# Moving the products of x into the adjacency loop of a one-core graph and transformer kernel

## The chip, the cores and the metric

One Trainium2 chip, one core. The metric is device time in microseconds (us) of one launch. The core has TensorE (PE: matmuls; PEld: its weight loads), VectorE (DVE), ScalarE (ACT), GpSimd (POOL) and SyncE (SP, which issues most DMAs). Each works through its own program in order; semaphores tie them together. A suffix q in the profile (PEq, DVEq, ACTq) means an engine's sequencer, which handles waits, registers and DMA issues.

## What is computed

1250 nodes of 512 features, 41250 edges (20000 random pairs in both directions, and a loop at each node, sorted by destination). The part that the change touches, cut from the reference (x is layer-normalised by the kernel ahead of it; a transformer layer follows behind it):

```python
edge_weight = sigmoid(edge_attr @ conf_w.T + conf_b)[:, 0]
deg = zeros(N).at[row].add(1.0)
deg_inv_sqrt = where(deg > 0, rsqrt(deg_safe), 0.0)
norm = deg_inv_sqrt[row] * deg_inv_sqrt[col] * edge_weight
out = zeros_like(x).at[col].add(x[row] * norm[:, None])
return out @ lin_w.T + lin_b
```

The kernel swaps the order: it makes y = dis * (x lin_w^T) once per node, gathers all edge weights into a dense adjacency matrix `adj_sum` (1250 x 1250, ten tiles of 125 rows), and multiplies the two. Everything that goes through TensorE in 16 bits is split into a high and a low half, and a product is three matmuls: high by high, high by low, low by high.

## The kernel before

Nodes lie in NT = 10 tiles of TP = 125 rows, edges in EC = 330 chunks of 125, and 66 groups (NG) of GC = 5 chunks. Three stages matter here.

**The front.** VectorE compares each edge's source node (its tile and its place within) with a ramp and so makes one-hot rows, in ten parts of 33 chunks: `source_hots` (L398; `lo_hot`, place within the tile), and once `half_hots` (`hi_hot`, the tile). TensorE multiplies the two chunk by chunk in `degrees(part)` and adds the node degrees up in one bank, DEG. VectorE also makes: `x_statistics` and `x_scales` of the five tiles of each half (mean, variance, inverse root with a step of refinement), `bounds` (lowest and highest destination of each group), `base_table` (where each group's window starts, how many passes the loop takes), `logits` and `weights` (edge weights in two halves). ScalarE zeroes most of `adj_sum`, makes the high half of the linear weights (`lin_high`), and GpSimd behind it the low half in two steps (L543, L544, then `w_split`). For each tile t of x: ScalarE normalises (`normalise`), TensorE turns it in four transposes (`x_turn`) into a bank, ScalarE reads the high half out (`xT_high`), VectorE the low half (`x_low`, `xT_low`), TensorE multiplies by the weights in 4 x 3 = 12 matmuls of 512 columns (`y_product`), and ScalarE copies the result to `xs` (`y_out`). There are two places for turned tiles (`x_turned[t % 2]`), two banks for turns and two for products, so a tile's turn waits for the low half of the one two ahead. TensorE's order, written out by hand, is: product of t, turn of t + 2, one part of degrees.

**Behind the degrees**, ScalarE and GpSimd compute `dis`, the inverse roots of the degrees (ScalarE's log and exp with a table load each). Then ScalarE scales each tile of y by `dis` (`y_scaled`, L1064) and copies its high half (L1066), and GpSimd subtracts for the low half (L577): ten of each. This runs while VectorE and TensorE are in the loop already.

**The adjacency loop.** For each chunk c VectorE makes a key (L1434): 125 x 230, one-hot rows over a window of 23 destinations by 10 source tiles, times the edge weight, in two 16-bit halves. TensorE multiplies `lo_hot` of the chunk by both halves (L708, two matmuls of 230 columns) and adds the group's five chunks up in one of two banks. When the keys of group g are made, VectorE adds the window of group g - 1 to `adj_sum` (L1426). Keys lie in a ring of ten. From group 12 (ACT_FROM) on, chunk 1 of each group gets its key from ScalarE in three instructions (`by_act`). The loop's count of passes is read at run time; one pass covers this data. Behind it, `summed` multiplies `adj_sum` by y and waits for all of y first.

Of the kernel before, what the change touches and what calls it, by code (L numbers as in the profile page):

```python
# [18 lines left out]
N, D, E = 1250, 512, 41250  # L19
# [20 lines left out]
ACT_FROM = 12  # L40
# [22 lines left out]
def build(nc, A, out):  # L63
    ctx = ExitStack()
    with ctx:
# [3 lines left out]
        def sem(name):  # L69
            return ctx.enter_context(nc.semaphore(name))  # L70
# [12 lines left out]
        def view(at, dt, *dims, parts=128):  # L83
            size = 2 if dt in (F16, BF16) else 4
            n = int(np.prod(dims)) * size
            n4 = (n + 3) // 4
            v = arena[0:parts, at // 4:at // 4 + n4]
            if dt != F32:
                v = v.bitcast(dt)
            v = v[:, 0:int(np.prod(dims))]  # L90
            if len(dims) == 2:
                v = v.rearrange("p (a b) -> p a b", b=dims[1])
            if len(dims) == 3:
                v = v.rearrange("p (a b c) -> p a b c", b=dims[1], c=dims[2])
            return v
# [34 lines left out]
        x_turned = [[view(OREG + 2048 * b + 1024 * i, F16, KD, TP) for i in range(2)] for b in range(2)]  # L130
# [117 lines left out]
        y_tmp, y_high, y_low = sem("y_tmp"), sem("y_high"), sem("y_low")  # L248
# [156 lines left out]

        def by_act(c):
            return c % GC == ACT_AT and c >= GC * ACT_FROM

# [4 lines left out]
        def _(sp):  # L413
# [85 lines left out]
        def _(pool):  # L499
# [75 lines left out]
            for t in range(NT):  # L575
                pool.wait_ge(y_high, t + 1)
                g.tensor_tensor(y_halves[:, t, 1, :], y_scaled[t % 2], y_halves[:, t, 0, :], ALU.subtract).then_inc(y_low, 1)  # L577
# [71 lines left out]
        def _(pe):  # L649
# [14 lines left out]
            def x_turn(t):  # L664
                pe.wait_ge(x_normal, t + 1)
                if t >= 2:
                    pe.wait_ge(xT_low, t - 1)
                for k in range(KD):
                    last = nc.tensor.transpose(PS[:, 2048 + 512 * (t % 2) + TP * k:2048 + 512 * (t % 2) + TP * (k + 1)],
                                               xs[:, t, 128 * k:128 * (k + 1)], ident[0:TP, 0:TP])  # L670
                last.then_inc(x_transposed, 1)

            def y_product(t):
                pe.wait_ge(xT_low, t + 1)
                if t >= 2:
                    pe.wait_ge(y_copied, t - 1)
                hi, lo = x_turned[t % 2]
                for k in range(KD):
                    for j, (x_, w_) in enumerate(((hi, WH[0]), (hi, WL[0]), (lo, WH[0]))):
                        last = mm_(PS[0:TP, O_BANK - 512 + 512 * (t % 2):O_BANK - 512 + 512 * (t % 2) + D], x_[:, k, :], w_[:, k, :],  # L680
                                   start=(k == 0 and j == 0), stop=(k == KD - 1 and j == 2))
                last.then_inc(y_done, 1)

            mm_(DEG, zeros[:, :], iota[:, 0:NT], start=True, stop=False)
            x_turn(0)
            x_turn(1)
# [3 lines left out]
            pe.wait_ge(w_split, 1)  # L690
            for t in range(NT):
# [9 lines left out]
            pe.sem_inc(hot_free, RING)  # L701
            pe.wait_ge(table_ready, 1)
# [92 lines left out]
            pe.wait_ge(y_low, NT)  # L795
# [205 lines left out]
        def _(act):  # L1001
# [16 lines left out]
            act.wait_ge(w_loaded, 16)  # L1018
            a_(WH[0], w_in, ACT.Copy, scale=WS).then_inc(lin_high, 1)
# [4 lines left out]
            def y_out(t):  # L1024
                act.wait_ge(y_done, t + 1)
                a_(xs[:, t, :], PS[0:TP, O_BANK - 512 + 512 * (t % 2):O_BANK - 512 + 512 * (t % 2) + D], ACT.Copy).then_inc(y_copied, 1)
# [7 lines left out]
            normalise(0)  # L1034
            normalise(1)
            for t in range(NT):
                act.wait_ge(x_transposed, t + 1)
                if t >= 2:
                    act.wait_ge(y_done, t - 1)
                a_(x_turned[t % 2][0], PS[:, 2048 + 512 * (t % 2):2048 + 512 * (t % 2) + KD * TP].rearrange("p (k n) -> p k n", n=TP),  # L1040
                   ACT.Copy).then_inc(xT_high, 1)
                if t == 0:
                    half_root(1)
                if t + 2 == HALVES[1][0]:
                    act.wait_ge(x_scale, 2)
                if t + 2 < NT:
                    normalise(t + 2)
                if t >= 1:
                    y_out(t - 1)
# [3 lines left out]
            y_out(NT - 1)  # L1053
# [7 lines left out]
            for t in range(NT):  # L1061
                if t >= 2:
                    act.wait_ge(y_low, t - 1)
                a_(y_scaled[t % 2], xs[:, t, :], ACT.Identity, scale=dis[:, t:t + 1]).then_inc(y_tmp, 1)  # L1064
                act.wait_ge(y_tmp, t + 1)
                a_(y_halves[:, t, 0, :], y_scaled[t % 2], ACT.Copy).then_inc(y_high, 1)  # L1066

# [3 lines left out]
            with act.Fori(0, edges, EC) as e0:  # L1071
                act.wait_ge(moved, e0 + 1)
                seen = 0
                for c in range(EC):
                    if by_act(c):
# [7 lines left out]
                        a_(key[:, :, 0], distance[i], ACT.Relu, scale=w_neg[:, 1, g:g + 1],  # L1083
                           bias=w_act[:, 1, g:g + 1]).then_inc(act_key_made, 5 if c >= GC * (ACT_FROM + 1) else c + 1)
                act.sem_inc(act_key_made, EC - seen)
                act.sem_inc(distances, EC - seen)
# [164 lines left out]
        def _(dve):  # L1251
# [121 lines left out]
            def x_low(t):  # L1373
                dve.wait_ge(xT_high, t + 1)
                hi, lo = x_turned[t % 2]
                v.scalar_tensor_tensor(lo, PS[:, 2048 + 512 * (t % 2):2048 + 512 * (t % 2) + KD * TP].rearrange("p (k n) -> p k n", n=TP),
                                       1.0, hi, ALU.mult, ALU.subtract).then_inc(xT_low, 1)
# [363 lines left out]
```

## Time and profile before

| | us |
|---|---|
| time, median of 3 runs (1596.19 to 1597.0) | 1596.84 |
| the profiled execution, its time | 1596.45 |
| its span on the core | 1594.6 |
| TensorE busy | 1458.7 (91%) |
| VectorE busy | 1080.2 (68%) |
| ScalarE busy | 801.0 (50%) |
| GpSimd busy | 402.1 (25%) |

The span is cut by the profile into views: the chain of waits (the chain of work that ended last, followed back from the end), groups of instructions by line (busy time, mean ns, and what ended the idle time ahead of them), the timeline (instructions in order of time, neighbours of the same kind merged), and windows (busy time of each engine in a stretch, with the granted TensorE clock as a share of 2.4 GHz). "Busy" of the whole span says little here: TensorE's 91% is an average over stages with different limits, and the two that the change touches end at about 200 us.

### The profile page before, as it was taken

To read this page: it belongs to the slowest core of one execution; us is meant where nothing else is said; L and a number is where in the kernel's file an instruction comes from. 1 tells how busy PE (TensorE), PEld (TensorE's weight loads), DVE (VectorE), ACT (ScalarE), POOL (GpSimd) and SP (SyncE) were. 2 spreads that over 40 slices of the span, in tenths; PEclk is the share of its full clock that TensorE was granted. 3 is DMA by queue.
4 is the path that set the end of the run, shared out by engine and by line. 5 is a ranking of instruction groups with operands and counts; after the bars stand their busy time and mean duration, and the time that the engine had idled before them with its cause. 6 is when DMAs were issued, how large, how long until landed. Compare 5 with 4: busy or idle time off the path is not lost.

```text
span 1594.6 us, 37706 instructions
## 1 busy us (share of the span) xinstructions
PE 1458.7 (91%) x15322; PEld 889.4 (56%) x15322; DVE 1080.2 (68%) x1612; ACT 801.0 (50%) x1099; POOL 402.1 (25%) x233
## 2 busy tenths in 40 slices
PE   3978899699999999899999989999999997699898
PEld 3756657454556556554555655446566554455565
DVE  6699965565989887453777849569889875555100
ACT  4369833222877878312576751247878880321000
POOL 2030031250121212540011243501211226585000
PEclk9989999799999999999999999999999998799999
DMA  4000041220000000110000000310000002301000
GB/s 123 1 1 2 2 117 58 79 80 1 2 2 2 2 2 2 50 64 1 1 3 2 2 28 27 91 34 2 2 2 2 2 2 78 92 27 53 13 26 26
DMA packets 12668, 44.20 MB, mean 28 GB/s; under 512 B 3740, under 2 KB 3990, under 8 KB 9205
## 3 DMA queue, kind: packets, MB, share of 16 engines
q1 hardware_dynamic: 11207, 39.47, 8.3%
q10 hardware_dynamic: 1308, 2.56, 0.7%
q8 instruction: 112, 1.84, 0.5%
q14 instruction: 41, 0.34, 0.1%
HBM read 34.35 MB, written 7.68 MB: 26 GB/s over the span
## 4 chain that ended last, share of the span: by engine, by line
PE 68%; DVE 14%; issue 9%; ACT 4%; PEld 2%; DMA 1%; POOL 1%; DVEq 1%; ACTq 0%; SPq 0%; POOLq 0%
PE PS L727 20%; PE PS L760 8%; PE PS L853 8%; PE PS L870 7%; PE PS L742 5%; DVE arena L1434 4%; PE PS L929 4%; PE PS L772 4%; DVE arena L1579 3%; PE PS L933 3%; PE PS L931 3%; ACT arena L1183 2%; PE PS L855 2%; DVE arena L1569 1%; POOL arena L572 1%
## 5 line engine op out<-in xcount | busy, mean ns | idle before, releaser
L1579 DVE TENSOR_REDUCE arena<-PS 128x2 f32<-128x1024 f32 (+7 forms) x316 | 313.2, 998 | 32.5 <-PE PS L870 25.2
L727 PE MATMUL PS<-arena 128*128 128x512 f16 (+1 forms) x1728 | 315.5, 345 | 20.6 <-DVE arena L1540 9.2
L1174 ACT ACTIVATE arena<-PS 128x1024 f32<-128x1024 f32 (+4 forms) x324 | 266.7, 823 | 113.0 <-PE PS L855 82.3
L572 POOL TENSOR_TENSOR arena<-arena 128x708 f16<-128x708 f32 (+9 forms) x81 | 136.6, 1686 | 682.2 <-ACT arena L1183 682.2
L1569 DVE TENSOR_TENSOR arena<-arena 128x708 f16<-128x708 f32 (+7 forms) x243 | 239.7, 987 | 61.4 <-ACT arena L1183 58.8
L1183 ACT ACTIVATE arena<-arena 128x1024 f16<-128x1024 f32 (+4 forms) x324 | 275.4, 851 | 0.0
L727 PEld LDWEIGHTS PS<-arena 128*128 x1728 | 170.3, 99 | 165.4 <-issue 30.9
L929 PEld LDWEIGHTS PS<-arena 128*128 128x128 f16 (+1 forms) x2040 | 183.3, 97 | 122.1 <-issue 90.6
L929 PE MATMUL PS<-arena 128*128 128x65 f16 (+1 forms) x2040 | 220.7, 195 | 24.9 <-DVE arena L1614 13.8
L853 PE MATMUL PS<-arena 64*128 64x354 f16 (+8 forms) x1944 | 218.4, 330 | 2.3 <-ACT arena L1191 2.1
L931 PE MATMUL PS<-arena 128*128 128x64 f16 (+1 forms) x2040 | 218.3, 192 | 0.0
L933 PE MATMUL PS<-arena 128*128 128x65 f16 (+1 forms) x2040 | 217.7, 193 | 0.0
L870 PE MATMUL PS<-arena 64*128 64x512 f16 (+7 forms) x1896 | 211.4, 332 | 4.8 <-DVE arena L1579 4.2
L933 PEld LDWEIGHTS PS<-arena 128*128 128x128 f16 (+1 forms) x2040 | 187.4, 97 | 0.0
L931 PEld LDWEIGHTS PS<-arena 128*128 128x128 f16 (+1 forms) x2040 | 187.2, 98 | 0.0
L1464 DVE TENSOR_SCALAR arena<-arena 128x1250 f32 x48 | 74.0, 1542 | 125.7 <-ACT arena L1141 125.4
L760 PE MATMUL PS<-arena 128*125 128x512 f16 x600 | 134.9, 389 | 6.0 <-DVE arena L1466 4.4
L870 PEld LDWEIGHTS PS<-arena 64*128 64x128 f16 (+1 forms) x1896 | 88.3, 97 | 84.0 <-DVE arena L1579 11.0
L760 PEld LDWEIGHTS PS<-arena 128*125 x600 | 84.0, 140 | 56.8 <-issue 11.3
L708 PE MATMUL PS<-arena 125*125 125x230 f16 x660 | 94.4, 283 | 18.1 <-DVE arena L1434 18.0
L855 PE MATMUL PS<-arena,ones_b 64*128 64x354 bf16 (+8 forms) x648 | 106.6, 325 | 0.0
L1434 DVE TENSOR_SCALAR arena<-iota,arena 125x230 f32<-125x230 f16 x276 | 100.7, 445 | 6.1 <-issue 6.1
(216 smaller groups left out, 1638.8 us busy)
## 6 DMA issues: line engine op xcount, KB each, us to landing
arena<-x_spill SPq DMA_DIRECT2D x2, 2240.0 KB
arena<-in_tm_w SPq DMA_DIRECT2D x4, 1024.0 KB, 4.8
arena<-in_up_w SPq DMA_DIRECT2D x4, 1024.0 KB, 4.9
arena<-in_dn_w SPq DMA_DIRECT2D x4, 1024.0 KB, 4.9
x_spill<-arena SPq DMA_DIRECT2D x4, 896.0 KB
arena<-in_cr_w SPq DMA_DIRECT2D x3, 1024.0 KB, 4.8
out<-arena SPq DMA_DIRECT2D x10, 250.0 KB
arena<-in_x ACTq DMA_DIRECT2D x2, 1120.0 KB
```

Of the source, the lines that this page charges most:

```text
L727: last = mm_(PS[:, b * ACC + s:b * ACC + e], w[:, k, ds(m * 128, 128)], v[:, k, s:e], start=(k == 0 and i == 0), stop=(k == KD - 1 and i = ...
L760: last = mm_(PS[0:TP, b * ACC:b * ACC + D], v[:, u * KD + k, ds(i * TP, TP)], w[:, k, :], start=(u == 0 and k == 0 and j == 0), stop=(u == ...
L853: mm_(acc[h], k2[k_][head_rows(h), p, keys], q2[q_][head_rows(h), p, s:e], start=(i == 0), stop=False)
L870: last = mm_(acc[h], q2[q_][head_rows(h), p, queries], k2[k_][head_rows(h), p, s:e], start=(n_ == 0), stop=(n_ == 2 and not diag))
L929: mm_(out_, p_hi[u % 3][0:rows_, h, cols], v_one[0:rows_, kt, head, 0:HD + 1], start=(kt == 0 and j == 0), stop=False, skip_group_check=True)
L931: mm_(out_[:, 0:HD], p_hi[u % 3][0:rows_, h, cols], v_low[0:rows_, kt, head, :], start=False, stop=False, skip_group_check=True)
L933: last = mm_(out_, p_lo[u % 3][0:rows_, h, cols], v_one[0:rows_, kt, head, 0:HD + 1], start=False, stop=end, skip_group_check=True)
L1174: a_(e32[u % 3][0:rows_, :, 0:e - s], PS[0:rows_, at:at + 1024].rearrange("p (h c) -> p h c", h=2)[:, :, 0:e - s], ACT.Exp).then_inc(S["ex ...
L1183: a_(p_hi[u % 3][0:rows_, :, 0:e - s], e32[u % 3][0:rows_, :, 0:e - s], ACT.Copy).then_inc(S["hi"], 1)
L1434: v.tensor_scalar(key_both[:, c % RING, :], iota[:, :], krel[:, c:c + 1], w_both[:, c:c + 1], ALU.is_equal, ALU.mult).then_inc(key_made, 2 ...
L1569: v.tensor_tensor(p_lo[u % 3][0:rows_, :, 0:e - s], e32[u % 3][0:rows_, :, 0:e - s], p_hi[u % 3][0:rows_, :, 0:e - s], ALU.subtract).then_ ...
L1579: v.tensor_reduce(part_max[g % 2][0:rows_, :, t - CHUNKS[c][0], r], PS[0:rows_, at0:at0 + 1024].rearrange("p (h c) -> p h c", h=2)[:, :, 0 ...
```

## The change

- `y_product` leaves the front and is cut into single matmuls: 120 of them are put into the loop's program on TensorE, two per group from group 1 on, behind chunks 1 and 3 (`y_matmul`). ScalarE reads a finished tile of y in ten groups (8, 14, ... 62; `y_read_in`), scaled by `dis` straight from the bank, and copies the high half; GpSimd's subtraction follows in a loop of its own. In those groups ScalarE makes no key.
- ScalarE's keys start at group 5, not 12.
- Each of the ten turned tiles gets a place of its own (`places`), and turns go through four banks; some places are laid over edge data and over the weights' staging buffer, so ScalarE waits for `bounds_ready`, `logit_ready` and `w_split` ahead of tiles 4, 5 and 6. Three tiles are normalised ahead, not two.
- ScalarE makes the high half of the linear weights behind tile 4, not first of all; their load goes behind three other loads on SP's queue.
- TensorE's front holds turns and degrees alone, in a new order. VectorE's order in the front is new as well: bounds, half_hots and a part of one-hots stand ahead of x's statistics, and parts alternate with low halves.

```diff
-ACT_FROM = 12
+ACT_FROM = 5
+XT_BANKS = [2048, 2560, 3072, 3584]
+Y_STEP = EC // NT
+Y_EVERY = 6
+Y_READ = 8
...
+        def y_read_in(g):
+            t, r = divmod(g - Y_READ, Y_EVERY)
+            return t if r == 0 and 0 <= t < NT else None
...
-            return c % GC == ACT_AT and c >= GC * ACT_FROM
+            return c % GC == ACT_AT and c >= GC * ACT_FROM and y_read_in(c // GC) is None
+        def y_matmul(c):
+            g, r = divmod(c, GC)
+            q = 2 * (g - 1) + (r == 3)
+            return (q // 12, q % 12 // 3, q % 3) if r in (1, 3) and g >= 1 and q < 12 * NT else None
...
-            load(LIN, A["lin_w"])
             sp.dma_start(attr, A["attr_t"]).then_inc(attr_in, 16)
             sp.dma_start(confw[:, :], A["conf"].broadcast_to([TP, 4])).then_inc(conf_in, 16)
             sp.dma_start(dst_i, A["dst_t"]).then_inc(dst_in, 16)
+            load(LIN, A["lin_w"])
...
+            with pool.Fori(0, edges, EC) as e0:
+                for t in range(NT):
+                    pool.wait_ge(y_high, e0 + Y_STEP * (t + 1))
+                    g.tensor_tensor(y_halves[:, t, 1, :], y_scaled[t % 2], y_halves[:, t, 0, :], ALU.subtract).then_inc(y_low, Y_STEP)
...
+            pool.sem_inc(y_all, 1)
...
             pe.wait_ge(hi_ready, 1)
             degrees(0)
             degrees(1)
+            degrees(2)
+            for t in range(3):
+                x_turn(t)
+            degrees(3)
+            x_turn(3)
+            x_turn(4)
+            degrees(4)
+            x_turn(5)
+            x_turn(6)
+            for part in range(5, 8):
+                degrees(part)
+                x_turn(part + 2)
+            degrees(8)
+            degrees(9)
+            mm_(DEG, zeros[:, :], iota[:, 0:NT], start=False, stop=True).then_inc(deg_done, 1)
+            pe.sem_inc(hot_free, RING)
+            pe.wait_ge(xT_low, NT)
             pe.wait_ge(w_split, 1)
-            for t in range(NT):
-                y_product(t)
-                if t + 2 < NT:
-                    x_turn(t + 2)
-                if t + 2 < HOT_PARTS and t < 3:
-                    degrees(t + 2)
-                if 4 <= t < HOT_PARTS - 1:
-                    degrees(t + 1)
...
                     last.then_inc(hot_free, 1)
+                    if y_matmul(c) is not None:
+                        y_product(e0, *y_matmul(c))
...
+            def y_out(e0, t):
+                act.wait_ge(y_done, e0 + Y_STEP * (t + 1))
+                act.wait_ge(y_low, e0 + Y_STEP * (t + 1))
+                a_(y_scaled[t % 2], PS[0:TP, XT_BANKS[2 + t % 2]:XT_BANKS[2 + t % 2] + D], ACT.Identity,
+                   scale=dis[:, t:t + 1]).then_inc(y_copied, Y_STEP)
+                act.wait_ge(y_copied, e0 + Y_STEP * (t + 3))
+                a_(y_halves[:, t, 0, :], y_scaled[t % 2], ACT.Copy).then_inc(y_high, Y_STEP)
...
+            x_after = {4: (bounds_ready, 1), 5: (logit_ready, 1), 6: (w_split, 1)}
+            for t in range(3):
+                normalise(t)
             for t in range(NT):
                 act.wait_ge(x_transposed, t + 1)
+                if t in x_after:
+                    act.wait_ge(*x_after[t])
...
+                if t == 4:
+                    act.wait_ge(w_loaded, 16)
+                    a_(WH[0], w_in, ACT.Copy, scale=WS).then_inc(lin_high, 1)
...
-            x_statistics(0)
             bounds()
-            x_scales(0)
             half_hots()
             source_hots(v, 1)
+            x_statistics(0)
+            source_hots(v, 2)
+            x_scales(0)
+            source_hots(v, 3)
             x_low(0)
             x_statistics(1)
             x_low(1)
+            logits()
+            x_low(2)
             x_scales(1)
-            source_hots(v, 2)
-            x_low(2)
-            source_hots(v, 3)
+            source_hots(v, 4)
+            x_low(3)
+            x_low(4)
             base_table()
-            x_low(3)
-            logits()
-            source_hots(v, 4)
...
-            for t in range(4, NT):
-                x_low(t)
-                if t + 1 < HOT_PARTS:
-                    source_hots(v, t + 1)
-                if t == 7:
+            for part in range(5, HOT_PARTS):
+                source_hots(v, part)
+                x_low(part)
+                if part == 7:
                     weights()
```

## Rows read from the trace of the kernel before

**Rows 1.** Chain of waits, first 330 us: start us, length us, what.
```profile
80.11 1.69 PEld PS L662 x28
...
83.21 0.88 DVE arena L1434 x3
```

**Rows 2.** Groups by line, 0 to 140 us: count, busy us, mean ns, idle.
```profile
L680 PE MATMUL PS<-arena 128*125 128x512 f16 x120 | 32.0, 422 | 0.0
...
L577 POOL TENSOR_TENSOR arena<-arena 125x512 f16<-125x512 f32 x10 | 11.7, 1174 | 2.4 <-ACT arena L1066 2.0
```

**Rows 3.** Timeline of the front, VectorE and ScalarE: start us, length us, instructions.
```profile
9.56 2.32 DVE L401 TENSOR_TENSOR arena<-arena,iota 125x4158 f16<-125x4158 f16 x1
...
17.84 3.07 DVE L1359 BATCH_NORM_STATS2 stat<-arena 125x6 f32<-125x512 f32 x5 [5.95 <-DMA arena<-in_x]
...
21.76 0.79 DVE L1279 TENSOR_REDUCE dmm<-arena 66x1 f32<-66x625 int32 x1
...
24.28 1.87 DVE L1284 TENSOR_TENSOR arena<-arena,iota 125x3300 f16<-125x3300 f16 x1
...
26.07 2.32 DVE L401 TENSOR_TENSOR arena<-arena,iota 125x4158 f16<-125x4158 f16 x1
...
28.30 0.67 DVE L1376 SCALAR_TENSOR_TENSOR arena<-PS,arena 128x500 f16<-128x500 f32 x1
28.89 3.05 DVE L1359 BATCH_NORM_STATS2 stat<-arena 125x6 f32<-125x512 f32 x5
...
32.87 0.21 ACT L1012 ACTIVATE rstd<-rstd 125x5 f32<-125x5 f32 x1 [5.88 <-DVE rstd L1365]
...
42.32 0.21 DVE L1298 COPY bases_f<-PS 1x66 f32<-1x66 f32 x1
...
47.05 2.32 DVE L401 TENSOR_TENSOR arena<-arena,iota 125x4158 f16<-125x4158 f16 x1
...
63.52 0.68 DVE L1376 SCALAR_TENSOR_TENSOR arena<-PS,arena 128x500 f16<-128x500 f32 x1 [2.05 <-ACT arena L1040]
...
69.41 0.33 DVE L1398 TENSOR_SCALAR arena<-arena 125x330 f32<-125x330 f32 x1
...
71.53 0.68 DVE L1376 SCALAR_TENSOR_TENSOR arena<-PS,arena 128x500 f16<-128x500 f32 x1 [0.20 <-ACT arena L1040]
```

**Rows 4.** Timeline of the front, TensorE's matmuls.
```profile
25.27 1.93 PE L669 MATMUL PS<-ident,arena 125*128 125x125 f32 x8 [0.70 <-ACT arena L1022]
...
26.99 7.15 PE L662 MATMUL PS<-arena 125*125 125x10 f16 x66
...
51.80 5.36 PE L680 MATMUL PS<-arena 128*125 128x512 f16 x12
...
62.66 2.78 PE L680 MATMUL PS<-arena 128*125 128x512 f16 x12
```

**Rows 5.** Timeline of the front, GpSimd's weight split.
```profile
15.57 1.90 POOL L543 TENSOR_SCALAR arena<-arena 128x2048 f32<-128x2048 f32 x1 [10.40 <-ACT arena L1019]
...
17.56 4.06 POOL L544 TENSOR_TENSOR arena<-arena 128x2048 f16<-128x2048 f32 x1
```

**Rows 6.** Windows: stretch, its us, busy of each engine, granted clock, DMA.
```profile
52.00:54.00 2.00, 2.00 (x6) 1.02 (x6) 0.30 (x1) 0.00 (x0) 0.00 (x0) 0.50 0.00 0
...
112.00:190.00 78.00, 68.07 (x505) 49.80 (x505) 78.00 (x254) 75.87 (x152) 0.00 (x0) 1.00 0.01 2
```

**Rows 7.** Timeline of the loop: loads, keys, one y scaling, the last addition.
```profile
84.62 2.06 PEld L708 LDWEIGHTS PS<-arena 125*125 125x125 f16 x20
...
90.25 0.72 ACT L1064 ACTIVATE arena<-arena,dis 125x512 f32<-125x512 f32 x1 [1.71 <-POOLq L558]
...
92.18 4.85 DVE L1434 TENSOR_SCALAR arena<-iota,arena 125x230 f32<-125x230 f16 x5
...
132.11 1.33 DVE L1434 TENSOR_SCALAR arena<-iota,arena 125x230 f32<-125x230 f16 x4
...
197.35 0.40 DVE L1426 SCALAR_TENSOR_TENSOR arena<-PS,arena 125x230 f32 x1 [0.40 <-PE PS L708]
```

More of the change, by code:

```diff
@@ L129, in build @@
         y_halves = view(WSL + UNIT, F16, NT, 2, D, parts=TP)
-        x_turned = [[view(OREG + 2048 * b + 1024 * i, F16, KD, TP) for i in range(2)] for b in range(2)]
+        places = [OREG, OREG + 2048, WSL + UNIT + ROW, WSL + UNIT + ROW + 2048, R1 + 51200, R1 + 56576] + [WST + 2048 * i for i in range(4)]
+        x_turned = [[view(at + 1024 * i, F16, KD, TP) for i in range(2)] for at in places]
         y_scaled = [view(OREG + 4096 + 2048 * i, F32, D, parts=TP) for i in range(2)]
@@ L247, in build @@
             sem(s) for s in ("x_normal", "x_transposed", "xT_high", "xT_low", "y_done", "y_copied"))
-        y_tmp, y_high, y_low = sem("y_tmp"), sem("y_high"), sem("y_low")
+        y_high, y_low, y_all = sem("y_high"), sem("y_low"), sem("y_all")
         key_made, hot_free, added, moved, adj_done = (sem(s) for s in ("key_made", "hot_free", "added", "moved", "adj_done"))
@@ L573, in attention @@
                                         p_hi[u % 3][0:rows_, :, 0:e - s], ALU.subtract).then_inc(S["lo_pool"], 1)
-            for t in range(NT):
-                pool.wait_ge(y_high, t + 1)
-                g.tensor_tensor(y_halves[:, t, 1, :], y_scaled[t % 2], y_halves[:, t, 0, :], ALU.subtract).then_inc(y_low, 1)
+            pool.sem_inc(y_low, 2 * Y_STEP)
+            pool.wait_ge(table_ready, 1)
+            edges = pool.value_load(passes[0:1, 0:1], min_val=EC, max_val=EC * ((N - 1) // WIN + 1))
+            with pool.Fori(0, edges, EC) as e0:
+                for t in range(NT):
+                    pool.wait_ge(y_high, e0 + Y_STEP * (t + 1))
+                    g.tensor_tensor(y_halves[:, t, 1, :], y_scaled[t % 2], y_halves[:, t, 0, :], ALU.subtract).then_inc(y_low, Y_STEP)
+                pool.wait_ge(y_low, e0 + (EC + 2 * Y_STEP))
+            pool.sem_inc(y_all, 1)
             pool.wait_ge(linb_in, 16)
@@ L665, in x_turn, with y_product @@
                 pe.wait_ge(x_normal, t + 1)
-                if t >= 2:
-                    pe.wait_ge(xT_low, t - 1)
+                if t >= 4:
+                    pe.wait_ge(xT_low, t - 3)
                 for k in range(KD):
-                    last = nc.tensor.transpose(PS[:, 2048 + 512 * (t % 2) + TP * k:2048 + 512 * (t % 2) + TP * (k + 1)],
+                    last = nc.tensor.transpose(PS[:, XT_BANKS[t % 4] + TP * k:XT_BANKS[t % 4] + TP * (k + 1)],
                                                xs[:, t, 128 * k:128 * (k + 1)], ident[0:TP, 0:TP])
                 last.then_inc(x_transposed, 1)
[L673 to L682, printed above, removed]
+            def y_product(e0, t, k, j):
+                if (k, j) == (0, 0):
+                    pe.wait_ge(y_copied, e0 + Y_STEP * (t + 1))
+                x_, w_ = ((0, WH[0]), (0, WL[0]), (1, WH[0]))[j]
+                last = mm_(PS[0:TP, XT_BANKS[2 + t % 2]:XT_BANKS[2 + t % 2] + D], x_turned[t][x_][:, k, :], w_[:, k, :],
+                           start=(k == 0 and j == 0), stop=(k == KD - 1 and j == 2))
+                if (k, j) == (KD - 1, 2):
+                    last.then_inc(y_done, Y_STEP)
             mm_(DEG, zeros[:, :], iota[:, 0:NT], start=True, stop=False)
-            x_turn(0)
-            x_turn(1)
             pe.wait_ge(hi_ready, 1)
@@ L689, in _ @@
             degrees(1)
-            pe.wait_ge(w_split, 1)
-            for t in range(NT):
-                y_product(t)
-                if t + 2 < NT:
-                    x_turn(t + 2)
-                if t + 2 < HOT_PARTS and t < 3:
-                    degrees(t + 2)
-                if 4 <= t < HOT_PARTS - 1:
-                    degrees(t + 1)
+            degrees(2)
[12 more added lines that the diff above has]
+            degrees(9)
             mm_(DEG, zeros[:, :], iota[:, 0:NT], start=False, stop=True).then_inc(deg_done, 1)
             pe.sem_inc(hot_free, RING)
+            pe.wait_ge(xT_low, NT)
+            pe.wait_ge(w_split, 1)
             pe.wait_ge(table_ready, 1)
@@ L793, in turned_tiles @@
                     last.then_inc(zT_done, 1)
-            pe.wait_ge(y_low, NT)
+            pe.wait_ge(y_all, 1)
             for j in range(7):
@@ L1052, in _ @@
                     a_(ew, ew, ACT.Sigmoid, bias=confw[:, 3:4]).then_inc(ew_ready, 1)
-            y_out(NT - 1)
+            act.sem_inc(y_copied, 2 * Y_STEP)
             act.wait_ge(deg_done, 1)
@@ L1060, in _ @@
             act.wait_ge(dis_ready, 1)
[L1061 to L1066, printed above, removed]
             act.wait_ge(table_ready, 1)
@@ L1072, in _ @@
                 act.wait_ge(moved, e0 + 1)
-                seen = 0
+                seen = made = 0
                 for c in range(EC):
+                    if c % GC == ACT_AT and y_read_in(c // GC) is not None:
+                        y_out(e0, y_read_in(c // GC))
                     if by_act(c):
@@ L1083, in _ @@
                         a_(key[:, :, 0], distance[i], ACT.Relu, scale=w_neg[:, 1, g:g + 1],
-                           bias=w_act[:, 1, g:g + 1]).then_inc(act_key_made, 5 if c >= GC * (ACT_FROM + 1) else c + 1)
+                           bias=w_act[:, 1, g:g + 1]).then_inc(act_key_made, c + 1 - made)
+                        made = c + 1
                 act.sem_inc(act_key_made, EC - seen)
@@ L1374, in x_low @@
                 dve.wait_ge(xT_high, t + 1)
-                hi, lo = x_turned[t % 2]
-                v.scalar_tensor_tensor(lo, PS[:, 2048 + 512 * (t % 2):2048 + 512 * (t % 2) + KD * TP].rearrange("p (k n) -> p k n", n=TP),
+                hi, lo = x_turned[t]
+                v.scalar_tensor_tensor(lo, PS[:, XT_BANKS[t % 4]:XT_BANKS[t % 4] + KD * TP].rearrange("p (k n) -> p k n", n=TP),
                                        1.0, hi, ALU.mult, ALU.subtract).then_inc(xT_low, 1)
-            x_statistics(0)
             bounds()
-            x_scales(0)
             half_hots()
             source_hots(v, 1)
+            x_statistics(0)
+            source_hots(v, 2)
+            x_scales(0)
+            source_hots(v, 3)
             x_low(0)
```

21 lines of the change are left out of this document (5 added, 16 removed).

## The prediction

> **What bounds the kernel now.** The change touches two stages, the front (up to the first key) and the adjacency loop, so I read them apart. The chain of waits comes first: it leaves the front through the one-hot products of `degrees` on TensorE (28 of the last 33 are named, 1.69 us, 0.060 us each) and enters the loop at 83.21, when VectorE makes the first key [rows 1]. What fills TensorE ahead of that is in the groups by line: 120 products of x with the weights, 32.0 us of busy time [rows 2]. VectorE waits there: its low half of a turned tile at 63.52 stood idle 2.05 us until ScalarE had read the tile, which TensorE had turned late [rows 3]. So the front belongs to TensorE, and VectorE has slack in it. The loop is the other way round: from 112 to 190 VectorE is busy 78.00 of 78.00 us, TensorE 68.07, ScalarE 75.87 [rows 6]. Those 254 VectorE instructions are five per group (four keys, one addition): 78.00 x 5 / 254 = 1.54 us per group, 66 groups. Taking the products from the first stage to the second is right only if TensorE has room in 1.54 us.
>
> **The front after the change, on VectorE's clock.** I add up VectorE's new order with start-to-start steps of the old one [rows 3]. A part of one-hots (26.07 to 28.30) is 2.23; a low half (28.30 to 28.89) 0.59; bounds with one x_scales (21.76 to 24.28) 2.52, of which two reductions of 0.79, overlapping a little, are 1.43 and the scales 1.09; half_hots (24.28 to 26.07) 1.79; x_statistics (28.89 to ScalarE's root at 32.87) 3.98; base_table, one low half and logits together (42.32 to 47.05) 4.73; weights (69.41 to 71.53, a wait included) 2.1.
> Part 0 starts at 9.56, so it ends at 11.8. Bounds 1.43, half_hots 1.79 and part 1 fill what was 5.95 us of waiting for x, up to 17.3; x lands at 17.84 as before. (Its queue is ScalarE's; on SP's the linear weights now go behind three smaller loads. A shift of x by 1 us either way moves all by as much, and is in the range. The weights' load, 12 us before, has until about 41.) Then x_statistics to 21.8, part 2, scales and part 3 to 27.4. The first low half needs a turn, which TensorE now does behind degrees(2).
> Here the first unknown enters: TensorE's pace without the products. At 26.99, ahead of every product, 66 one-hot products took 7.15 us, 0.108 each; the last parts ran at 0.060 [rows 1, 4]. Twelve big products took 5.36 us at 51.80, where the granted clock was 0.50 (the 1.2 GHz level), and 2.78 at 62.66 [rows 4, 6]. I read the pace at 26.99 as that of the lower level too. A part is then 2.0 or 3.57 us, and a turn (two in 1.93 at 25.27) up to 0.96.
> At the low pace degrees(2) runs 24.0 to 27.6, the turn and ScalarE's read end at 29.2, and x_low(0) at 29.8 (28.89 before). To it I add x_statistics 3.98, three low halves 1.8, the 4.73, scales 1.09 and part 4 2.23: 43.6. What is left is parts 5 to 9 with a low half each, 5 x 2.82 = 14.1, and weights 2.1: 59.8, if nothing interferes.
>
> **The weight split under the one-hots** interferes. GpSimd's two steps for the linear weights, 1.90 and 4.06 us, ran at 15.57 to 21.6 beside statistics [rows 5]. Now ScalarE makes the high part only behind tile 4's read (about 41), so GpSimd works from 43 to 49, against parts 5 and 6, and ScalarE's read of tile 6 waits for it, then x_low(6) on VectorE, then parts 7 to 9 queued behind that. The trace of before has no part of one-hots beside such a step. The nearest row is in the loop: five keys that GpSimd's subtractions overlap took 4.85 us, where four alone take 1.33 [rows 7]. Ends: nothing (all of it falls into waits) to 5.96; I take 5, as keys and one-hots are both queued without a gap. Part 6 is then ready at 43.6 + 2.82 + 2.23 + 5 = 53.7, and VectorE is done at 64.8.
> TensorE at the low pace still has four parts and two turns from 53.7: 4 x 3.57 + 2 x 0.96 = 16.2, so 69.9. At the high pace it ends 2.0 behind part 9 (64.2): 66.2. The first key came 1.1 us behind the last one-hot product before, with products between; I take it at that product's end, and 1.1 as the upper end. Between 66.2 and 69.9 I take 69.5, since the only row without products ahead of it is at the low pace. **The loop starts 83.2 - 69.5 = 13.7 us earlier.**
> The Trainium skill says in "TensorE: Matmul & The Clock Gate" (Part 1) that activity lifts the throttle, so that sustained work ends at 2.4 GHz; by that alone the start would be 66.2 and the time 3.3 us less than my sum. The 7.15 us of uninterrupted one-hot products at half pace speak against it, and the third rival below is that case.
>
> **The loop after the change.** VectorE's keys: ScalarE now takes groups 5 to 65 less the ten in which it reads y, 51, against 54 from group 12 on. Three keys go back to VectorE at 1.33 / 4 = 0.33 [rows 7]: +1.0. In its ten groups ScalarE scales y (0.72 at 90.25 [rows 7]) and copies it, two instructions that fit in 1.54.
> GpSimd's ten subtractions, 11.7 us [rows 2], stay ten and stay in the loop, but stand alone, six groups apart. Before, 66 groups with 276 keys would take (1.54 with four keys, 0.33 for one more) 66 x 1.54 + 12 x 0.33 = 105.6; the loop took 114.5 (83.21 to the end of the last addition, 197.75 [rows 1, 7]), so they cost about 9. Alone, each could block a key for its whole 1.17 or hide under an addition: 7 to 11.7. I take 10, +0.9.
> TensorE: ten loads in 1.03 us when keys are waiting (20 in 2.06 [rows 7]), and two big products at 2.78 / 12 = 0.23 [rows 4]: 1.03 + 0.46 = 1.49 of 1.54. It fits by 0.05, at 2.4 GHz alone. From an idle front the first two groups may run at the lower level, 0.45 a product [rows 4]; a group of slack hides most, +0.5 (0 to 3).
> Covered: tiles turned ahead need no wait, as each has its own place; the wait of product t for y of t-2 is released five groups (7.7 us) early; GpSimd's last subtraction ends three groups ahead of the end, so `y_all` holds nobody; ScalarE comes from the degrees' chain to its first key in group 5, 9 us into the loop, where before it was through to the first scaling by `dis` (90.25) 7.0 us behind the first key. Uncovered, each would cost its excess only. The stages behind the loop are the same instructions; their clock may differ by 1 us or so.
> **Sum**, against the profiled execution of 1596.45 us (span 1594.6; 0.4 under the median of 1596.84): -13.7 + 1.0 + 0.9 + 0.5 = -11.3, **1585.1**.
>
> **Rivals.**
> Forecast, as summed: 1580 to 1590, chance 0.60.
> (1) The locks are full: GpSimd's 5.96 and 11.7 are lost entirely, +1.0 and +1.7 over my values: 1587.8 alone, with 1.1 for the late first key 1588.9, and if TensorE's 1.49 turns out as 1.60 in fifty groups, +3: 1592. Chance 0.14. For it: 4.85 us for five keys. Against it: 9 of 11.7 before. The Trainium skill, "SBUF — State Buffer" (section "SBUF: two separate sides"), calls the pair that VectorE and GpSimd share an exclusive lock held for the whole instruction, which is this case; by it the time would be 1587.8.
> (2) The front does not shorten: x_low(6) behind the split, or x's landing, becomes the front's bound and eats ten us more. 1595 to 1597, chance 0.04. Against it: all of VectorE's work adds up to 60 us of 83.
> (3) TensorE is at the high pace in the front and the split falls into waits: start 64 to 66, 1578 to 1581. Chance 0.17.
> (4) Slower: TensorE becomes the loop's bound, because it enters from a thin front and stays at 1.2 GHz. A group is then 10 x 0.19 (230 columns at 1.2 GHz) + 2 x 0.45 = 2.8 us against 1.54. Nine such groups (1.26 each) give the 11.3 back; 33 of them give 1585 + 42 = 1627. For it: the granted 0.50 of 52 to 54 stood in a stretch in which TensorE was busy 2.00 of 2.00 us [rows 6]. Against: from 112 to 190 the granted clock was 1.00 with less work per group. Chance 0.05.
> About 0.2% (3.2 us) is what a measurement of this kernel can tell from no change. Faster by more holds the forecast, (1) and (3): 0.91; within it (2): 0.04; slower (4): 0.05. The range leaves out (4), (2) and the tips: 1577 to 1592.5.
>
> **What would show it.** In the trace of after: the first key between 66 and 70 (step one); one-hots of parts 5 or 6 at over 4 us beside GpSimd's weight split (step two); the last `degrees` at 0.108 or 0.060 (step three); keys of 1.2 to 1.4 us at ten isolated places; VectorE still without idle time at 1.54 a group, with TensorE at 1.5. Wrong it would be if VectorE waits for TensorE inside the loop, if the front's end is ScalarE's, or if the loop is longer than 118 us.

## The result, and the profile after

| | before | after |
|---|---|---|
| median of the runs, us | 1596.51 (1593.40 to 1597.00) | 1585.43 (1585.05 to 1586.66) |
| the profiled execution, us | 1596.45, span 1594.6 | 1586.66, span 1584.8 |
| first key on VectorE, at us | 83.21 | 70.47 |
| last addition of the loop ends, at us | 197.75 | 186.84 |
| loop, first key to that end, us | 114.54 | 116.37 |
| from there to the end of the span, us | 1396.85 | 1397.96 |

The ratio is 0.9936 (95% interval 0.9919 to 0.9953); the forecast was 1585.1 us. The profiled execution won 9.8 us: 12.74 in the front, 1.83 given back in the loop, 1.11 behind it. The last is no more than the scatter of that stretch: in this execution and the eight runs below it took 1396.2 to 1400.7 us.

**The front.** The timeline of VectorE in the kernel after; L406 makes one-hots, L1385 statistics, L1402 the low half of a turned tile, L1336 the end of the window table, L1460 keys. It answers to [rows 3].

```profile
17.22 3.05 DVE L1385 BATCH_NORM_STATS2 stat<-arena 125x6 f32<-125x512 f32 x5
...
28.72 0.68 DVE L1402 SCALAR_TENSOR_TENSOR arena<-PS,arena 128x500 f16<-128x500 f32 x1 [1.99 <-ACT arena L1069]
...
42.43 2.08 DVE L1336 TENSOR_TENSOR arena<-arena 125x330 f32<-125x330 f32 x1
44.55 6.06 DVE L406 TENSOR_TENSOR arena<-arena,iota 125x4158 f16<-125x4158 f16 x1
50.53 0.66 DVE L1402 SCALAR_TENSOR_TENSOR arena<-PS,arena 128x500 f16<-128x500 f32 x1
51.12 2.31 DVE L406 TENSOR_TENSOR arena<-arena,iota 125x4158 f16<-125x4158 f16 x1
...
64.64 0.68 DVE L1402 SCALAR_TENSOR_TENSOR arena<-PS,arena 128x500 f16<-128x500 f32 x1 [0.93 <-ACT arena L1069]
70.47 3.18 DVE L1460 TENSOR_SCALAR arena<-iota,arena 125x230 f32<-125x230 f16 x10 [5.15 <-issue]
```

VectorE no longer waits for x ahead of its statistics (5.95 us before). Part 5 of the one-hots takes 6.06 us where part 6 takes 2.31. VectorE is through at 65.3 and then idle for 5.15 us: as before, the front's end is not its own. The timeline of GpSimd shows what lay beside 42.43 to 50.53, the weight split of [rows 5] in its new place:

```profile
42.20 1.97 POOL L559 TENSOR_SCALAR arena<-arena 128x2048 f32<-128x2048 f32 x1 [37.01 <-ACT arena L1079]
44.25 4.18 POOL L560 TENSOR_TENSOR arena<-arena 128x2048 f16<-128x2048 f32 x1
```

The timeline of TensorE's matmuls names the end; L684 is `degrees` (33 products of 10 columns are a part), L691 turns, L722 the product that closes the degrees. It answers to [rows 4].

```profile
15.12 7.20 PE L684 MATMUL PS<-arena 125*125 125x10 f16 x66 [0.53 <-DVE arena L1310]
...
50.66 3.68 PE L684 MATMUL PS<-arena 125*125 125x10 f16 x33 [5.91 <-DVE arena L406]
54.20 1.07 PE L691 MATMUL PS<-ident,arena 125*128 125x125 f32 x4
55.07 3.63 PE L684 MATMUL PS<-arena 125*125 125x10 f16 x33
...
63.78 7.15 PE L684 MATMUL PS<-arena 125*125 125x10 f16 x66
70.78 0.25 PE L722 MATMUL PS<-iota,zeros 125*125 125x10 f16 x1
```

TensorE waits 5.91 us for the slow part 5, and from 50.66 it has no gap. Its one-hot products run at 0.108 us from the first to the last; those of 0.060 at the end of the degrees before [rows 1] are gone. VectorE's first key starts 0.3 us ahead of the closing product (70.47, 70.78): it waits for a semaphore that TensorE's program sets behind that product, and did not have to wait for the product's end. TensorE itself goes on into the loop without a gap.

**The loop.** Groups by line, 70 to 187 us (L1460 keys, L1452 additions, L733 the loop's own matmuls, L699 the products that moved in, L597 GpSimd's subtractions):

```profile
L733 PE MATMUL PS<-arena 125*125 125x230 f16 x660 | 100.1, 279 | 6.5 <-DVE arena L1460 5.8
L1460 DVE TENSOR_SCALAR arena<-iota,arena 125x230 f32<-125x230 f16 x279 | 99.7, 418 | 5.1 <-issue 5.1
...
L699 PE MATMUL PS<-arena 128*125 128x512 f16 x120 | 46.0, 384 | 0.0
...
L1452 DVE SCALAR_TENSOR_TENSOR arena<-PS,arena 125x230 f32 x66 | 25.4, 385 | 1.1 <-PE PS L733 1.1
...
L597 POOL TENSOR_TENSOR arena<-arena 125x512 f16<-125x512 f32 x10 | 12.4, 1240 | 91.3 <-ACT arena L1054 91.3
```

These answer to [rows 2]: the products that moved still have 120 matmuls (0.38 us each, some of it overlapped), the subtractions take 12.4 us instead of 11.7. VectorE waits for TensorE 1.1 us in 66 additions. The timeline of the loop, to be read beside [rows 7], has one of these waits, an undisturbed group of five keys, and one of the ten groups with a subtraction beside it:

```profile
75.98 0.40 DVE L1452 SCALAR_TENSOR_TENSOR arena<-PS,arena 125x230 f32 x1 [0.49 <-PE PS L733]
76.30 1.63 DVE L1460 TENSOR_SCALAR arena<-iota,arena 125x230 f32<-125x230 f16 x5
77.84 0.39 DVE L1452 SCALAR_TENSOR_TENSOR arena<-PS,arena 125x230 f32 x1
...
126.23 2.47 DVE L1460 TENSOR_SCALAR arena<-iota,arena 125x230 f32<-125x230 f16 x5
...
126.70 1.24 POOL L597 TENSOR_TENSOR arena<-arena 125x512 f16<-125x512 f32 x1 [9.16 <-ACT arena L1054]
...
128.62 0.39 DVE L1452 SCALAR_TENSOR_TENSOR arena<-PS,arena 125x230 f32 x1
```

From the first of the five keys to the addition behind them are 2.39 us (126.23 to 128.62) against 1.54 (76.30 to 77.84): a subtraction of 1.24 us costs 0.85. And the windows of the kernel after (stretch, its us, busy of PE, PEld, DVE, ACT, POOL, granted clock, DMA share, GB/s), which answer to [rows 6]:

```profile
50.00:70.00 20.00, 19.34 (x170) 19.34 (x171) 14.29 (x17) 1.76 (x3) 0.00 (x0) 1.00 0.01 2
...
112.00:182.00 70.00, 65.33 (x478) 51.18 (x477) 70.00 (x209) 59.94 (x114) 8.68 (x7) 1.00 0.01 2
...
182.00:184.00 2.00, 2.00 (x13) 2.00 (x12) 2.00 (x7) 1.47 (x3) 0.00 (x0) 0.50 0.00 0
```

VectorE bounds the loop as before (70.00 of 70.00). Note the first line: the granted clock reads 1.00 over one-hot products that run at 0.108 us. The last line is near the loop's end, where the granted clock fell to 0.50.

### The profile page after: what moved, and what is told of

It reads as the page before. It is cut to its first block, busy times and chain, and to the rows that moved or that the text cites. A ratio compares the mean times of both kernels' runs of the same rounds, so it can differ in the third digit from the quotient of the medians.

```text
span 1584.8 us, 37729 instructions
## 1 busy us (share of the span) xinstructions
PE 1457.9 (92%) x15322; PEld 904.8 (57%) x15322; DVE 1086.8 (69%) x1615; ACT 792.3 (50%) x1080; POOL 403.1 (25%) x233
## 4 chain that ended last, share of the span: by engine, by line
PE 71%; DVE 14%; issue 7%; ACT 5%; POOL 1%; DVEq 1%; DMA 0%; ACTq 0%; POOLq 0%
PE PS L754 18%; PE PS L787 8%; PE PS L880 8%; PE PS L897 7%; PE PS L769 5%; PE PS L956 4%; PE PS L799 4%; PE PS L733 4%; DVE arena L1605 3%; PE PS L960 3%; PE PS L958 3%; ACT arena L1209 2%; PE PS L882 2%; DVE arena L1595 1%; PE PS L684 1%
## 5 line engine op out<-in xcount | busy, mean ns | idle before, releaser
L1490 DVE TENSOR_SCALAR arena<-arena 128x1250 f32 x48 | 68.6, 1430 | 127.0 <-ACT arena L1167 126.8
L733 PE MATMUL PS<-arena 125*125 125x230 f16 x660 | 100.1, 279 | 6.5 <-DVE arena L1460 5.8
L1460 DVE TENSOR_SCALAR arena<-iota,arena 125x230 f32<-125x230 f16 x279 | 99.7, 418 | 5.1 <-issue 5.1
```

## The experiments

Two questions stood: what the front's new end hangs on (GpSimd's lock, TensorE's pace, or VectorE's order), and what the loop pays for the products. Each run is read by its own first key and loop, as e2, e3, e5 and e6 are one execution each; the runs of the kernel before beside them had medians of 1597.58 (e1 to e4) and 1595.19 us (e5 to e8).

### e1: the weights' low half on VectorE, in one step

```diff
-            link(g.tensor_scalar(w_in, w_in, WS, 1.0, ALU.mult, ALU.mult))
-            link(g.tensor_tensor(WL[0], w_in, WH[0], ALU.subtract))
...
                 source_hots(v, part)
+                if part == 5:
+                    dve.wait_ge(lin_high, 1)
+                    link(v.scalar_tensor_tensor(WL[0], w_in, WS, WH[0], ALU.mult, ALU.subtract))
```

> VectorE makes the low half of the linear weights in one step behind part 5 of the one-hots; GpSimd's two steps (1.97 and 4.18 us in the trace of after) are gone from the front. Theory, the lock in the front costs 5.3 us of path (part 5 of the one-hots took 6.06 us for 2.32, the step ahead of it 2.08 for 0.51) and TensorE's last five parts shift with part 5: first key at 65.2 for 70.47, time 1580.2. Rival, the split falls into waits and the low pace of TensorE sets the end anyway: first key at 70 to 70.5, time 1585.4.

Measured: 1582.46 us (1581.87 to 1583.51), ratio 0.9906 (0.9889 to 0.9922), first key 67.02, loop 115.76. Timelines of VectorE, then of TensorE:

```profile
43.81 2.33 DVE L406 TENSOR_TENSOR arena<-arena,iota 125x4158 f16<-125x4158 f16 x1
46.05 2.29 DVE L1430 SCALAR_TENSOR_TENSOR arena<-arena 128x2048 f16<-128x2048 f32 x1
...
67.02 3.19 DVE L1458 TENSOR_SCALAR arena<-iota,arena 125x230 f32<-125x230 f16 x10 [4.65 <-issue]
```

```profile
46.19 3.68 PE L677 MATMUL PS<-arena 125*125 125x10 f16 x33 [0.59 <-DVE arena L406]
...
51.56 3.68 PE L677 MATMUL PS<-arena 125*125 125x10 f16 x33 [0.75 <-DVE arena L406]
```

Part 5 takes 2.33 instead of 6.06 us, so its length was GpSimd's doing. The first key comes 3.45 us earlier, not the 5.3 that the lock took: statistics began 0.85 later in this run (18.07), and VectorE's own step of 2.29 us stands ahead of part 6, for which TensorE waits 0.75. VectorE is through at 62.4, and the end is still TensorE's.

### e2: products of 504 columns between the parts, to raise TensorE's clock

```diff
+            def warm(n):
+                for i in range(n):
+                    mm_(PS[0:TP, 512:512 + 4 * HOT], lo_hot[:, i, 0:TP], lo_hot[:, 0:4, :]..., start=True, stop=True)
...
             x_turn(6)
+            warm(14)
...
                 x_turn(part + 2)
+                warm(2)
             degrees(8)
+            warm(2)
```

> 22 extra products of 504 columns whose result nobody reads: 14 where TensorE stands idle ahead of part 5, and two behind each of parts 5 to 8. Theory, TensorE ends the front late only because it is at its lower clock: from part 5 on the one-hot products take 0.062 for 0.108 us each, a part 2.0 for 3.6, first key at 65.5 although work was added, time 1580.5. Rival, a one-hot product has its 0.108 us from something else (loads, or the keys' data), or the lower level is back at once: parts stay at 3.6, first key at 71 to 73, time 1586 to 1588.

Measured: 1585.44 us, first key 71.12, loop 115.40. TensorE's timeline (L707 the added products, L684 parts of degrees), and below it the windows of the same kernel:

```profile
44.52 4.38 PE L707 MATMUL PS<-arena 125*125 125x504 f16 x14
50.63 2.09 PE L684 MATMUL PS<-arena 125*125 125x10 f16 x33 [1.74 <-DVE arena L406]
...
53.46 3.38 PE L684 MATMUL PS<-arena 125*125 125x10 f16 x33
...
58.41 3.63 PE L684 MATMUL PS<-arena 125*125 125x10 f16 x33
```

```profile
50.00:53.00 3.00, 2.37 (x37) 2.37 (x38) 3.00 (x3) 0.00 (x0) 0.00 (x0) 1.00 0.02 5
53.00:58.00 5.00, 5.00 (x43) 4.54 (x42) 4.93 (x7) 0.78 (x2) 0.00 (x0) 0.58 0.00 0
58.00:70.00 12.00, 12.00 (x96) 11.05 (x95) 6.27 (x8) 0.98 (x2) 0.00 (x0) 0.50 0.01 1
```

Behind the fourteen products one part ran in 2.09 us: the pace of 0.108 is that of the clock's lower level, and the two paces of a part are 2.0 and 3.6. But the granted clock then fell to 0.50 while parts, turns and two products after each turn ran without a gap, and all further parts took 3.4 to 3.6. The clock can be raised in the front, but this did not keep it up, and the added work cost 0.65 us more than the one fast part gave. The time is that of after because the loop was 1.0 us shorter: its second addition did not wait for TensorE.

### e3: every product of x twice in the loop

```diff
                         y_product(e0, *y_matmul(c))
+                    if y_matmul(c) is not None:
+                        t, k, j = y_matmul(c)
+                        mm_(PS[0:TP, XT_BANKS[0]:XT_BANKS[0] + D], x_turned[t][0][:, k, :], WH[0][:, k, :], start=True, stop=True)
```

> Each product of x in the loop is followed by one more whose result nobody reads, 120 more of 512 columns. Theory, TensorE's group of 1.49 us fits by 0.05 under VectorE's 1.54: with four products a group it is 1.03 + 0.92 = 1.95, and ten cycles of six groups take 11.7 us where VectorE needs 10.4, so the loop is 13 us longer, VectorE waits in it for TensorE, time 1598. Rival, TensorE has far more room than that (loads and products overlap fully): loop within 2 us of 116.4, time 1585 to 1587.

Measured: 1598.96 us, first key 70.80, loop 128.43, 12.1 longer than after. The additions' group by line and one window:

```profile
L1455 DVE SCALAR_TENSOR_TENSOR arena<-PS,arena 125x230 f32 x66 | 26.1, 395 | 10.0 <-PE PS L733 9.9
```

```profile
112.00:190.00 78.00, 78.00 (x570) 63.97 (x569) 72.64 (x212) 62.10 (x115) 8.47 (x7) 1.00 0.01 2
```

Now TensorE bounds the loop (78.00 of 78.00) and the additions wait 9.9 us for it. With ten matmuls of the loop and four products a group, the 570 of this window are 1.92 us a group; less two products of 0.23 that is about 1.46 us, an estimate near the 1.49 by which the change was said to fit into 1.54. One pair of products is hidden, a second is not.

### e4 and e7: y's low half on VectorE, straight from the bank

e4 has this edit alone; e7 has it with e1's. GpSimd's loop goes, ScalarE writes the high half in one step, and VectorE follows behind the addition of the next group:

```diff
-                a_(y_scaled[t % 2], PS[...], ACT.Identity, scale=dis[:, t:t + 1]).then_inc(y_copied, Y_STEP)
-                a_(y_halves[:, t, 0, :], y_scaled[t % 2], ACT.Copy).then_inc(y_high, Y_STEP)
+                a_(y_halves[:, t, 0, :], PS[...], ACT.Identity, scale=dis[:, t:t + 1]).then_inc(y_high, Y_STEP)
...
                         add_window(g - 1)
+                    if g and y_read_in(g - 1) is not None:
+                        t = y_read_in(g - 1)
+                        dve.wait_ge(y_high, e0 + Y_STEP * (t + 1))
+                        v.scalar_tensor_tensor(y_halves[:, t, 1, :], PS[...], dis[:, t:t + 1], y_halves[:, t, 0, :], ALU.mult, ALU.subtract)
```

> In the loop VectorE makes the low half of y straight from the bank, and ScalarE the high half in one step; GpSimd's ten subtractions (1.24 us each) are gone. Theory, each of these blocks VectorE's keys for about 0.85 us (five keys 2.47 us for 1.62), and VectorE's own step costs 0.62: the loop is 2.3 us shorter, 114.1, time 1583.1, and no key takes over 0.5 us. Rival, the blocked time lies in waits that VectorE would have anyway: the ten steps come on top, loop 6 us longer, 1591.5.

Measured for e4: 1592.27 us (1590.93 to 1593.78), ratio 0.9967 (0.9954 to 0.9979). VectorE's timeline shows why it is slower than after:

```profile
77.25 3.18 DVE L1448 TENSOR_SCALAR arena<-iota,arena 125x230 f32<-125x230 f16 x10 [11.60 <-POOLq L576]
```

My edit had put VectorE's wait for `dis` ahead of the loop, so all keys stood behind GpSimd's last step for `dis` (76.48): 6.8 us of a new wait, with a first key at 77.25 instead of 70.47. The loop itself took 114.05. e7 has that wait inside the loop, ahead of the first use.

> Both of GpSimd's subtractions go to VectorE: the low half of the linear weights as in the first experiment, the low half of y as in the fourth, but with the wait for the inverse roots put at the first such step in the loop, not ahead of the loop. Theory, the locks cost what the two runs showed: first key at 67.0, loop 114.1 for 116.4, time 1585.4 - 3.0 - 2.3 = 1580.1. Rival, the loop of the fourth experiment was short only because it started late, when all chains were through: loop 116, time 1582.

Measured for e7: 1580.28 us (1579.99 to 1581.27), ratio 0.9902 (0.9884 to 0.9920), first key 66.34, loop 113.53, 2.8 shorter than after. Its timeline in the loop:

```profile
124.09 0.82 DVE L1454 SCALAR_TENSOR_TENSOR arena<-PS,dis,arena 125x512 f16<-125x512 f32 x1
124.75 1.40 DVE L1445 TENSOR_SCALAR arena<-iota,arena 125x230 f32<-125x230 f16 x4
```

Ten steps of 0.66 on VectorE (6.6) stand for ten of GpSimd's that cost 0.85 each (8.5). That makes 1.9 of the 2.8. The other 0.9 lies at the loop's two ends, where VectorE waited for TensorE in after and did not here; the moved steps do not touch these groups, so this part is not shown to be theirs. By the ratio to the runs beside them e7 and e1 (0.9906) are not apart: the gain is read from the loops, in which each of the ten steps is 0.66 long and each of the ten losses 0.85. A subtraction moved off VectorE for relief had cost VectorE more than doing it.

### e5: ScalarE's keys from group 12 again

```diff
-ACT_FROM = 5
+ACT_FROM = 12
```

> One constant undone: ScalarE's keys begin at group 12, not 5; VectorE makes the six keys of groups 5, 6, 7, 9, 10 and 11 itself. Theory, VectorE alone sets the loop's pace: loop 6 x 0.31 = 1.9 us longer, 118.3 for 116.4, time 1587.3. Rival, TensorE's cold start sets the pace of the first groups, so that the earlier keys gain nothing: loop 116.4, time 1585.4.

Measured: 1585.93 us, first key 70.64, loop 117.26, 0.9 longer than after. That looks like a middle between the two, but the timeline of VectorE tells them apart. It has the second addition, which in after waited 0.49 us at 75.98:

```profile
75.60 0.40 DVE L1452 SCALAR_TENSOR_TENSOR arena<-PS,arena 125x230 f32 x1
```

Each of the six edited groups takes 1.85 us instead of 1.54, so the six more keys on VectorE (285 instead of 279) cost 6 x 0.31 = 1.9 us, as the theory had it. Against them stand 0.6 us less in the loop's second group and 0.4 us less in its last three. Both lie outside the edited groups, and up to the second addition the two kernels have the same instructions, so the edit did not make them: TensorE's first products ran at 0.63 and then 0.38 us here, and twice at 0.63 in after. The early start of ScalarE was worth its full count.

### e6: twelve products behind each part of the front as well

```diff
                     mm_(DEG, lo_hot[:, c, 0:TP], hi_hot[:, c, :], start=False, stop=False)
+                warm(12)
```

> The moved work is put back into the front as an extra: 12 products of 504 columns behind each of the ten parts of degrees, results unread; the products in the loop stay. Theory, the gain comes from what TensorE no longer does in the front, less what its lower clock takes back: with the products TensorE comes to its higher level (parts at 2.0 for 3.6 us), but 120 x 0.23 = 28 us go on top of 20 + 6, from 15 on, so the first key is at 75 to 77, time 1590 to 1592. Rival, VectorE's new order and the ten places for turned tiles make the gain and the products were covered: first key at 70 to 71, time 1585 to 1586.

Measured: 1595.27 us, first key 80.82, loop 115.41. TensorE's timeline (L708 the added products):

```profile
24.93 2.74 PE L708 MATMUL PS<-arena 125*125 125x504 f16 x12
27.51 2.04 PE L684 MATMUL PS<-arena 125*125 125x10 f16 x33
...
43.82 3.68 PE L684 MATMUL PS<-arena 125*125 125x10 f16 x33 [4.40 <-DVE arena L406]
47.36 5.28 PE L708 MATMUL PS<-arena 125*125 125x504 f16 x12
```

With as many large products as before in the front, its end lies 10.35 us later and the whole gain but some 2 us is gone. So most of the gain, 10.35 of 12.74 us, comes from taking the products out, not from the new order of VectorE. The size was missed (80.8, not 75 to 77): the parts ran at 2.04 from the second on, but behind the 4.40 us in which TensorE waited for part 4 the pace was the lower one again, and twelve products took 5.28 us instead of 2.74.

### e8: e7, with two parts of one-hots made earlier

```diff
             x_low(0)
+            source_hots(v, 4)
             x_statistics(1)
...
             x_scales(1)
-            source_hots(v, 4)
+            source_hots(v, 5)
...
-            base_table()
...
             for part in range(5, HOT_PARTS):
-                source_hots(v, part)
+                if part + 1 < HOT_PARTS:
+                    source_hots(v, part + 1)
...
+            base_table()
```

TensorE turns tile 4 behind part 4, and tile p ahead of part p from 5 on.

> As the run with both low halves on VectorE, and parts 4 and 5 of the one-hots stand earlier in VectorE's order, the table of bases behind everything else in the front; TensorE turns a tile ahead of each part from 4 on. Theory, the front's end is TensorE's work at its lower clock (ten parts of 3.6 us and ten turns of 1.0 are 46 us from 15.1), so each gap of TensorE that is filled comes off: first key at 63.5 to 64.5, time 1576 to 1577. Rival, VectorE has no slack left in the front (its work ended at 62.3 in the first experiment): first key at 66 to 67, time 1579 to 1580.

Measured: 1577.83 us (1576.97 to 1579.55, five runs), ratio 0.9887 (0.9871 to 0.9904), first key 64.90, loop 114.4. TensorE's and VectorE's timelines:

```profile
41.87 3.68 PE L667 MATMUL PS<-arena 125*125 125x10 f16 x33 [0.29 <-DVE arena L406]
...
59.40 3.63 PE L667 MATMUL PS<-arena 125*125 125x10 f16 x33
62.88 0.25 PE L701 MATMUL PS<-iota,zeros 125*125 125x10 f16 x1
```

```profile
62.94 0.50 DVE L1311 TENSOR_TENSOR arena<-arena 125x330 f32<-125x330 f32 x1
64.90 1.33 DVE L1443 TENSOR_SCALAR arena<-iota,arena 125x230 f32<-125x230 f16 x4 [1.46 <-issue]
```

Of the gaps of 3.95 and 5.91 us in which TensorE waited for parts 4 and 5 after the change, 1.72 and 0.29 are left, and the degrees end at 63.1, still at the low pace. Now the window table, made last, ends the front at 63.44. The first key is 0.4 us behind the range expected. The loop is 0.9 longer than in e7 with the same instructions, and VectorE's timeline shows where:

```profile
70.53 0.40 DVE L1435 SCALAR_TENSOR_TENSOR arena<-PS,arena 125x230 f32 x1 [0.60 <-PE PS L712]
```

All of it lies in the second and third groups: TensorE's first three products took 0.62 to 0.63 us here, against 0.42 and then 0.38 in e7. This version beats both kernels.

## Why the prediction came out, step by step

| step | forecast | measured |
|---|---|---|
| x_low of tile 0 | 29.8 | 28.72 |
| loss beside the weight split | 5 | 1.57 + 3.74 = 5.3 |
| part 6 ready | 53.7 | 53.4 |
| a part, a turn, at the low pace | 3.57, 0.96 | 3.5, 0.87 |
| TensorE begins part 6 | 53.7 | 55.07 |
| first key | 69.5 (gain 13.7) | 70.47 (gain 12.74) |
| loop: keys back on VectorE | +1.0 | +0.9 |
| loop: subtractions alone | +0.9 | 0 |
| loop: TensorE's cold start | +0.5 | +0.6 |
| loop: its last three groups | 0 | +0.4 |

**The front** held but for one step. "TensorE at the low pace still has four parts and two turns from 53.7" overlooked what was queued ahead of part 6. Part 5 was ready at 50.53, and with the turn of tile 7 behind it TensorE needs 55.07 - 50.66 = 4.41 us, while VectorE makes a part and a low half in 2.82. So TensorE was late from part 5 on, 1.4 us at part 6. That its steps were a little shorter than taken (15.7 for 16.2) gave half a microsecond back, and the key came 0.3 ahead of the closing product: 69.9 + 1.4 - 0.5 - 0.3 = 70.5. That is outside the sign that the prediction had set for this step (66 to 70); its 69.5 had taken 0.4 off for the chance of the high pace. The 53.4 for part 6 holds errors that cancel: the first low half came 1.1 us early, and what followed took 0.9 longer than summed.

**The pace** decided between the forecast and the third rival, and the low one held: 0.108 in every part of the change. By the Trainium skill, "TensorE: Matmul & The Clock Gate" (Part 1), activity lifts the throttle. What the runs show is narrower: TensorE's pace rose behind fourteen products of 504 columns (e2), and 7.15 us of one-hot products in a row at the end of the front did not raise it. Taking large products away made the small ones behind them slower, 0.060 to 0.108 each; that was in the sum.

**The locks** were neither full (the first rival) nor nothing: 5.3 of the split's 6.15 us, and 8.5 of the subtractions' 12.4. The split's share, 5, was a choice near the upper of its two ends, and came out nearly right. The subtractions' share was mis-sized: 10 was taken out of "7 to 11.7". In the loop, 66 groups at 1.54, 15 more keys at 0.31, ten losses of 0.85 and 1.1 of waits make 115.9 of 116.37. Before, all ten lay beside three groups of five keys, the one of 4.85 us in [rows 7] and these two of VectorE's timeline:

```profile
97.25 5.08 DVE L1434 TENSOR_SCALAR arena<-iota,arena 125x230 f32<-125x230 f16 x5
...
102.56 3.43 DVE L1434 TENSOR_SCALAR arena<-iota,arena 125x230 f32<-125x230 f16 x5
```

Against 1.62 us for five undisturbed keys they lost 3.2, 3.5 and 1.8, again 8.5. Standing alone made the subtractions no dearer. The Trainium skill, "SBUF — State Buffer" (section "SBUF: two separate sides"), has the pair of ports that the two engines share held for a whole instruction; the trace agrees in kind (a part of 6.06 beside a step of 4.18, 2.33 when the step was gone), and what the sum has to use is the loss, 0.85 of 1.24.

**The loop** stayed VectorE's, with TensorE at about 1.46 a group by e3, so the slower rival's price was not met. "Wrong it would be if VectorE waits for TensorE inside the loop" happened in small: 0.49 at the second addition, where products still took 0.63 instead of 0.38, and 0.64 at the last addition, in which 0.40 was there before too, under a granted clock that had just been 0.50 (182 to 184); TensorE had been busy 1.21 of 2.00 us from 178 to 180, beside the last subtraction. The loop was 116.4 long, under the bound of 118.

**Luck.** That 1585.1 and 1585.43 are so close is in part luck. The sum was made from one profiled execution, and from that to the profiled execution of after the gain is 9.8 us, not 11.3: 1.0 less in the front, 0.6 more in the loop, and 1.1 lost behind the loop, where the prediction allowed 1 us and put nothing into the sum. The median of after lies 1.2 us under its profiled execution, that of before beside its own.

**What stays open**: the 1.1 us behind the loop, and what makes TensorE's pace rise sooner or later in the loop. The second addition waited 0.49 us in after, 0.32 in e1, 0.43 in e4 and 0.60 in e8, and not at all in e5 and e7, with the same instructions of the loop up to there.

## What to carry to other kernels

Work that an engine does ahead of a stage can move into the stage if that engine has room there by the stage's own count per group; count it with the clock level that holds there, and test it by doubling the moved work. When work leaves an engine, recount what stays at the pace that it will then have, and follow its queue part by part: the producer's time of the part is a start only if the engine has finished the part before. And before handing a subtraction to GpSimd to relieve VectorE, compare VectorE's own step with the loss beside GpSimd's: here 0.66 against 0.85 for a tile of y, 2.29 against 5.3 for the weights.

## What the runs showed of the hardware

The granted clock is no sure sign of the pace: from 50 to 70 us of the kernel after it reads 1.00 while a one-hot product takes 0.108 us, and in e2 the same products at the same 0.108 stand under 0.50. In the kernel after the reading is 1.00 from the start of the launch to its first fall behind 180 us, also where TensorE runs at the low pace; behind a fall it agrees with the lengths (0.50 in e2 from 58 to 70 with parts of 3.63, 1.00 in e6 from 64 to 82 with parts of 2.04). The length of a known instruction is the surer sign. A part of one-hots that took 2.32 us alone took 6.06 beside a GpSimd subtraction of 4.18.
